# Four GAT layers on 128 graphs: scores of four heads in one matmul, weights prepared during the first graphs, and own tiles for discarded products

## The chip, the cores and the metric

The kernel runs on one core of a Trainium2 chip. The metric is the device time of one execution in microseconds (us). The core has five engines that work side by side, each through its own queue in order: PE (TensorE, matmuls; its weight loads are shown apart as PEld), DVE (VectorE), ACT (ScalarE), POOL (GpSimd) and SP, which here only issues DMA transfers. They wait for one another by semaphores.

## The reference, cut to what matters

`x` is 128 graphs x 128 nodes x 512 features, `adj` 128 x 128 x 128 integers. Four graph attention layers follow one another on every graph; each adds its result to `x`:

```python
h = jnp.maximum(_layernorm(x, axis=-1), 0.0)      # ahead of every layer
x = x + _L0_gnn_ref(h, W, a, adj)                 # and L1, L2, L3
# L0, L1 (L2 mixes h itself, without W):
Wh = h @ W
e = leaky(s_i[:, :, None] + s_j[:, None, :])      # s_i = Wh @ a1, s_j = Wh @ a2
attention = softmax(where(adj > 0, e, -big)); y = act(attention @ Wh)
# L3: two GAT layers, first with four heads of 256, then one of 512
xl = (x @ W).reshape(B, N, H, F)
asrc = einsum('bnhf,hf->bnh', xl, a_src); adst = einsum('bnhf,hf->bnh', xl, a_dst)
e = leaky_relu(asrc[:, :, None, :] + adst[:, None, :, :], 0.2)
attn = softmax(where(mask[..., None], e, NEG_INF), axis=1)
out = einsum('bsdh,bshf->bdhf', attn, xl) + bias
```

## The kernel before, in words

One graph has 128 nodes, which are the 128 partitions, so a feature block is one tile of 128x512 and an attention matrix one of 128x128. The kernel names the stages 0, 1, 2 (layers L0 to L2), 3 (L3's layer of four heads) and 4 (its last one).

**Products in two parts.** fp32 matrices are split into a high part of type fp32r and the rest, also fp32r. `product()` (L496 to L500) multiplies a 128-wide chunk by a weight chunk with three matmuls of 512 columns: high by high (L498), high by rest (L499), rest by high (L500). y0 and y1 take four chunks each, prod3a and prod3b (both halves of the four heads) four each, prod4 eight; `mix()` (L503 to L505) does the same with the attention of stages 2 and 4. Transposes (matmuls against `eye`) and the mixes mixT0, mixT1, mix3a and mix3b are plain fp32 matmuls, which the trace shows as 48 pieces a graph.

**Turns.** In `in_turns()` every engine runs 128 + 8 turns. In turn t it does, for each stage, the piece that belongs to graph t - n; g0 is the newest graph, g5 an old one. Inside a turn every engine has an order written out by hand: a long list of `if gN:` blocks with waits. The order on PE, from the start of its turn: the row z4, mixT0, att3's transposes, y1, three chunks of y0, the transposes of h3 (L553), the last chunk of y0, mix3b, att4, mix3a, `score_rows` (L486), the mask's transpose (L586), prod3a and prod3b chunks with `scores` (L491 and L493) between them, stage 4's mix, the eight chunks of prod4 with the transposes z2 (L623), z1 (L633), z0 (L643) and att2 (L652) between them, att1's transpose (L659), stage 2's mix, a chunk of prod3b, mixT1 (L672), a chunk of prod3a.

**Scores of the four heads.** The score of head h between nodes i and j is s[h, i] + d[h, j]. `score_rows` multiplies the transposed h3 by `v3_r`, weights of 16 columns: s and d for four heads, high parts and rests, into 16 rows of `ps_rows3`. ACT copies them to `rows3` as high parts (L749), DVE puts their rests into rows 32 and up (L1118). `scores` then makes the sums of 4 x 128 columns by selecting rows:

```python
pe.matmul(ps_z3[:], rows3[:], sel_r[:, H:2 * H, :], start=True, stop=False)      # L491
for h in range(H):                                                              # L493
    mm = pe.matmul(ps_z3[:, h * P:(h + 1) * P], sel_r[:, h, :], rows3[:], start=False, stop=(h == H - 1))
```

**Scores of stages 0 to 2 and 4.** DVE takes two dot products of h with vectors held in every partition (dots0a at L984, dots0b at L988; L971 and L975 for stage 1, L963 and L967 for stage 2; both inputs lie in SBUF). Such a dot product writes its 128x512 products somewhere: here into the tiles x1, x2 and x3, whose values come later. PE turns the first result into a row, ACT adds and applies leaky (L789 for stage 2, L797 for 1, L816 for 0), DVE masks and takes the maximum, ACT exponentiates, DVE takes the reciprocal (rc2 at L992), ACT scales (attn2 at L808, attn1 at L824), PE transposes.

**Norms and splits on ACT and POOL.** norm0 to norm3 are ACT instructions (L759, L779, L775, L713) behind small POOL instructions. For stage 2 ACT copies h2 to its high part val_hi2 (L804) and POOL subtracts (val_lo2, L891, two inputs in SBUF). On ACT the order is: norm0, corrections for stage 4, leaky3, norm2, norm1, exp3, leaky2, exp2, leaky1, the mask's copy, val_hi2, attn2, exp1, leaky0, att_hi2, attn1, att1's copy, exp0. On DVE: max3, dots2a, dots2b, dots1a, dots1b, max2, dots0a, dots0b, rc2, max1.

**Setup.** `prepare_weights()` (L57 to L200) runs ahead of all that in a block of its own. It loads all weights (8 MB and vectors), splits them (ACT L134, POOL L150), takes the dot products of every weight row with the attention vectors on DVE (L186: 8 of 512 for w0, 8 for w1, 32 of 256 for w3's heads), turns them on PE and copies them; at its end the semaphores are cleared and all engines meet. Then the first x is loaded.

Of the kernel before, what the change touches and what calls it, by code (L numbers as in the profile page):

```python
# [5 lines left out]
ALU = mybir.AluOpType  # L6
ACT = mybir.ActivationFunctionType
# [4 lines left out]
P = 128  # L12
KSEL = 64
LOROW = 32
BIG = 1.0e30
# [4 lines left out]
OLDEST = 8  # L20


class Graph:


    def __init__(self, index, graphs):
        self.index, self.graphs = index, graphs
        self.slot = index % 2
        self.ring = index % 4

# [12 lines left out]
    def dma_count(self, back=0):  # L43
        return 16 * ((self.index - back) // 4 + 1)

# [11 lines left out]
def prepare_weights(nc, consts, dram):  # L57


    (eye, noteye, half, eps, zero, sel_r, w_hi, w_lo, v3_r, v_b, a4_b, bias3, bias4) = consts  # L60
    (w0, a0, w1, a1, wfc, afc, w3, as3, ad3, b3, w4, as4, ad4, b4, ident, sel) = dram
    H, FH = as3.shape
    F, HF = w3.shape
    O = wfc.shape[0]
    C = F // P
    NR = 4 * H

    with ExitStack() as ctx:
# [12 lines left out]
        afc_f = sb("afc", [O, 2])
        sel_f = sb("sel", [KSEL] + list(sel_r.shape)[1:])
        a_b = {0: sb("a0", [P, 2 * F]), 1: sb("a1", [P, 2 * F]), 3: sb("a3", [P, 2 * HF])}
        v_f = {0: sb("v0", [P, C, 2]), 1: sb("v1", [P, C, 2]), 2: sb("v2", [P, C, 2]), 3: sb("v3", [P, C, 2 * H])}
        junk = sb("junk", [P, 2, F])
        vfc = ctx.enter_context(nc.psum_tensor("setup_vfc", [P, C, 2], F32))
        v_row = [ctx.enter_context(nc.psum_tensor(f"setup_vrow{k}", [P, F], F32)) for k in range(6)]

        consts_loaded, biases_loaded = sem("consts_loaded"), sem("biases_loaded")
        w_loaded = {r: sem(f"w{r}_loaded") for r in SPLIT}  # L90
        a_loaded = {r: sem(f"a{r}_loaded") for r in SPLIT}
        hi_ready, lo_ready = sem("hi_ready"), sem("lo_ready")
# [1062 lines left out]
```

## Time and profile before

| what | value |
|---|---|
| median of three executions | 3320.06 us (3319.61 to 3322.35) |
| profiled execution: own time, span | 3323.44 us, 3321.4 us |
| PE busy | 3217.2 us (97%), 17824 instructions |
| PEld busy | 2669.4 us (80%) |
| DVE busy | 2597.2 us (78%) |
| ACT busy | 2466.9 us (74%) |
| POOL busy | 1501.5 us (45%) |
| last-ended chain | PE 96%, DVE 1%, ACT 1% |
| PE's granted clock | 0.988 of full on average |

A share of busy time is an average over the whole span. In a timeline a row is one instruction with its start, its duration and, in brackets, how long the engine had been idle before and what ended that. Matmuls are pipelined: the recorded end of one lies behind the start of the next, so times between starts are the ones to add. `sb_` names are tiles in SBUF, `ps_bank` any bank of PSUM.

### The profile page before, as it was taken

Reading aid. Unit: us, or ns where it says so; the run is one execution under the profiler, and the core shown is the slowest. Engines: PE = TensorE matmul, PEld = TensorE weight load, DVE = VectorE, ACT = ScalarE, POOL = GpSimd, SP = SyncE. Lnnn points to the kernel's source line nnn. Section 1 sums busy time; section 2 is a strip of 40 time slices with the busy share of each in tenths; the row PEclk is TensorE's granted clock in tenths of the full one; section 3 lists DMA queues with packets and bytes.
Section 4 is the critical chain, followed back from the end, with each engine's and each line's share of the span. In section 5 each row is a group of like instructions: output and inputs, shape, how many; then the busy total and the mean of one; then the engine's idle time right before and its main releaser. Section 6 shows DMA issues by size and latency. Waiting matters only on the chain.

```text
span 3321.4 us, 56190 instructions
## 1 busy us (share of the span) xinstructions
PE 3217.2 (97%) x17824; PEld 2669.4 (80%) x17824; DVE 2597.2 (78%) x8295; ACT 2466.9 (74%) x6412; POOL 1501.5 (45%) x2828
## 2 busy tenths in 40 slices
PE   1799999999999999999999999999999999999997
PEld 1688888888888888888888888888888888888886
DVE  6578878878878878878878878878878878878875
ACT  2577777777777777777777777777777777777774
POOL 3344444444444444444444444444444444444442
PEclk7899999999999999999999999999999999999999
DMA  3000000000000000000000000000000000000000
GB/s 133 14 23 26 23 26 26 22 26 25 23 26 25 23 26 26 22 26 26 23 26 26 23 26 26 23 26 26 22 26 26 22 27 25 23 26 26 22 21 16
DMA packets 59719, 89.20 MB, mean 27 GB/s; under 512 B 6464, under 2 KB 22976, under 8 KB 59424
## 3 DMA queue, kind: packets, MB, share of 16 engines
q1 hardware_dynamic: 59424, 85.62, 7.8%
q8 instruction: 142, 2.33, 0.3%
q14 instruction: 153, 1.25, 0.1%
HBM read 52.04 MB, written 33.55 MB: 26 GB/s over the span
## 4 chain that ended last, share of the span: by engine, by line
PE 96%; DVE 1%; ACT 1%; POOL 0%; issue 0%; DMA 0%; SPq 0%; DVEq 0%
PE ps_bank L498 22%; PE ps_bank L500 22%; PE ps_bank L499 22%; PE ps_bank L515 4%; PE ps_bank L672 4%; PE ps_bank L562 3%; PE ps_bank L573 3%; PE ps_bank L503 2%; PE ps_bank L486 2%; PE ps_bank L504 2%; PE ps_bank L505 2%; PE ps_bank L553 2%; PE ps_bank L522 2%; PE ps_bank L493 2%; PE ps_bank L659 1%; PE ps_bank L491 1%
## 5 line engine op out<-in xcount | busy, mean ns | idle before, releaser
L891 POOL TENSOR_TENSOR sb_val_lo<-sb_h,sb_val_hi 128x512 fp32r<-128x512 f32 x128 | 164.8, 1288 | 812.0 <-ACT sb_val_hi L804 812.0
L498 PE MATMUL ps_bank<-sb_w_hi,sb_hT_hi 128*128 128x512 f32 x1024 | 434.3, 424 | 0.0
L498 PE MATMUL ps_bank<-sb_w_hi,sb_mix_hi 128*128 128x512 f32 x1024 | 429.4, 419 | 1.6 <-DVE sb_mix_lo L1076 1.4
L499 PE MATMUL ps_bank<-sb_w_lo,sb_mix_hi 128*128 128x512 f32 x1024 | 407.1, 398 | 0.0
L500 PE MATMUL ps_bank<-sb_w_hi,sb_mix_lo 128*128 128x512 f32 x1024 | 406.4, 397 | 0.0
L500 PE MATMUL ps_bank<-sb_w_hi,sb_hT_lo 128*128 128x512 f32 x1024 | 405.7, 396 | 0.0
L499 PE MATMUL ps_bank<-sb_w_lo,sb_hT_hi 128*128 128x512 f32 x1024 | 404.0, 395 | 0.0
L1093 DVE TENSOR_TENSOR sb_hT_lo<-ps_bank,sb_hT_hi 128x512 fp32r<-128x512 f32 x128 | 88.6, 692 | 379.6 <-ACT sb_hT_hi L725 379.6
L853 POOL TENSOR_TENSOR sb_h<-sb_x,sb_h 128x512 f32<-128x512 f32 x128 | 165.3, 1292 | 318.8 <-ACT sb_h L717 318.8
L709 ACT ACTIVATE sb_h<-ps_bank 128x512 f32<-128x512 f32 x128 | 76.7, 599 | 217.1 <-PE ps_bank L500 217.1
L498 PE MATMUL ps_bank<-sb_w_hi,sb_h_hi_b 128*128 128x512 f32 x512 | 232.7, 455 | 0.0
L500 PEld LDWEIGHTS ps_bank<-sb_w_hi,sb_mix_lo 128*128 128x128 f32 x1024 | 193.5, 189 | 48.0
L500 PEld LDWEIGHTS ps_bank<-sb_w_hi,sb_hT_lo 128*128 128x128 f32 x1024 | 193.2, 189 | 47.2
L899 POOL TENSOR_TENSOR sb_h<-sb_x,sb_h 128x512 f32<-128x512 f32 x128 | 164.8, 1287 | 132.2 <-ACT sb_h L840 132.2
L498 PEld LDWEIGHTS ps_bank<-sb_w_hi,sb_mix_hi 128*128 128x128 f32 x1024 | 194.0, 189 | 37.3 <-DVE sb_mix_lo L1076 1.7
L499 PEld LDWEIGHTS ps_bank<-sb_w_lo,sb_mix_hi 128*128 128x128 f32 x1024 | 194.5, 190 | 35.0
L499 PEld LDWEIGHTS ps_bank<-sb_w_lo,sb_hT_hi 128*128 128x128 f32 x1024 | 194.3, 190 | 29.8
L498 PEld LDWEIGHTS ps_bank<-sb_w_hi,sb_hT_hi 128*128 128x128 f32 x1024 | 194.3, 190 | 29.1
L498 PE MATMUL ps_bank<-sb_w_hi,sb_h_hi_a 128*128 128x512 f32 x512 | 212.6, 415 | 0.0
L500 PE MATMUL ps_bank<-sb_w_hi,sb_h_lo_a 128*128 128x512 f32 x512 | 204.1, 399 | 0.0
L499 PE MATMUL ps_bank<-sb_w_lo,sb_h_hi_a 128*128 128x512 f32 x512 | 203.1, 397 | 0.0
L500 PE MATMUL ps_bank<-sb_w_hi,sb_h_lo_b 128*128 128x512 f32 x512 | 203.1, 397 | 0.0
(194 smaller groups left out, 10407.8 us busy)
## 6 DMA issues: line engine op xcount, KB each, us to landing
sb_x<-in_x SPq DMA_DIRECT2D x128, 256.0 KB, 2.6
out<-sb_x SPq DMA_DIRECT2D x128, 256.0 KB, 2.2
sb_adj_i<-in_adj SPq DMA_DIRECT2D x128, 64.0 KB, 1.7
setup_w<-in_w SPq DMA_DIRECT2D x2, 2048.0 KB, 17.5
setup_w<-in_w SPq DMA_DIRECT2D x2, 1024.0 KB, 9.3
setup_a<-in_a SPq DMA_DIRECT2D x2, 512.0 KB, 6.7
setup_a<-in_as SPq DMA_DIRECT2D x1, 512.0 KB, 10.7
setup_a<-in_ad SPq DMA_DIRECT2D x1, 512.0 KB, 12.0
```

What stands on the lines that cost most here:

```text
L498: pe.matmul(dst[:], a, wh[:, k, q * F:(q + 1) * F], start=(k == 0), stop=False)
L499: pe.matmul(dst[:], a, wl[:, k, q * F:(q + 1) * F], start=False, stop=False)
L500: return pe.matmul(dst[:], b, wh[:, k, q * F:(q + 1) * F], start=False, stop=(k == n - 1))
L515: mm = pe.matmul(ps_mixT0[:, c * P:(c + 1) * P], h0[:, c * P:(c + 1) * P], sc0[:], start=True, stop=True)
L562: mm = pe.matmul(ps_mix3b[:, f * P:(f + 1) * P], val3b[:, f * P:(f + 1) * P], att3[:, 2 + f // 2, :], start=True, stop=True)
L573: mm = pe.matmul(ps_mix3a[:, f * P:(f + 1) * P], val3a[:, f * P:(f + 1) * P], att3[:, 0 + f // 2, :], start=True, stop=True)
L672: mm = pe.matmul(ps_mixT1[:, c * P:(c + 1) * P], h1[:, c * P:(c + 1) * P], att1[:], start=True, stop=True)
L709: act.activation(h1[:], ps_y1[:], ACT.Relu, scale=-1.0).then_inc(neg1_done, 1)
L853: pool.tensor_tensor(h1[:], x1[:, g3.slot, :], h1[:], ALU.add).then_inc(resid1_done, 1)
L891: pool.tensor_tensor(val_lo2[:], h2[:], val_hi2[:].bitcast(F32), ALU.subtract).then_inc(val2_lo_done, 1)
L899: pool.tensor_tensor(h2[:], x2[:, g3.slot, :], h2[:], ALU.add).then_inc(resid2_done, 1)
L1093: dve.tensor_tensor(hT_lo3[:], ps_hT3[:], hT_hi3[:].bitcast(F32), ALU.subtract).then_inc(hT3_lo_done, 1)
```

## The change

It has three parts, and with them new orders of all five queues and other partners in the eight PSUM banks.

**One matmul for the scores.** `v3_r` has 72 columns: d at columns 0 to 7 (high parts, rests), s at 64 to 71, zeros between. ACT copies the high parts to two tiles (`rows` from row 64, `stat` from row 0), DVE puts the rests 32 rows further, POOL multiplies `rows`, repeated for four heads, by a pattern `pat` of zeros and ones, into `mov`. PE then multiplies once.

**Setup inside the turns.** `prepare_weights` is gone. Its loads, splits and dot products stand in the queues as `if gN and gN.first:` blocks, in turns 0 to 5, and land in tiles that are not yet needed: x3 (w0, then half of w3, then half of w4), val3a, val3b, sc3, att3, bias3, a4_b, x2. Where a tile is used again the load waits for its last reader.

**Own tiles.** The discarded products of the dot products for stages 0 to 2 go to `junk_a` and `junk_b`, not to x1, x2, x3; the wait for the store of four graphs ago moves from dots2a to the sum that makes x3.

The turns are cut elsewhere: mixT0, y0 and what follows belong to the turn of z0 (g0 instead of g1), so there are 128 + 7. The semaphores of x and adj loads go by slot of two. The cyclic order on PE, from its new start: prod4 chunk 0, mask, prod4 chunks 1 to 3, z2, prod4 chunk 4, prod3b chunks 1 and 2, z1, prod4 chunks 5 and 6, z0, att2, prod4 chunk 7, prod3a chunk 3, att1, stage 2's mix, mixT1, prod3b chunk 3, mixT0, att3, z4, y1, y0, h3's transposes, mix3b, att4, mix3a, score_rows, prod3b chunk 0, prod3a chunk 0, stage 4's mix, prod3a chunk 1, the scores, prod3a chunk 2. On ACT: ..., leaky3, norm2, norm1, exp3, leaky2, norm0, val_hi2, exp2, leaky1, the mask's copy, attn2, exp1, leaky0, att_hi2, attn1, att1's copy, exp0. DVE keeps its order of dots2, dots1, max2, dots0, rc2, max1. On SP the load of x for graph t stands in turn t behind the store of graph t - 7.

The diff, cut to its core:

```diff
+                if g2:                                                        # PE
+                    pe.wait_ge(d3_lo_done, g2.count())
+                    pe.wait_ge(s3_spread_done, g2.count())
+                    pe.matmul(ps_z3[:], stat[:], mov[:].rearrange("p h n -> p (h n)"), start=True, stop=True).then_inc(z3_sum_done, 1)
...
-                        mm = pe.matmul(ps_rows3[0:NR, 0:P], v3_r[:, c, :], part[:, c * P:(c + 1) * P],
+                        mm = pe.matmul(ps_rows3[0:SROW + 2 * H, 0:P], v3_r[:, c, :], part[:, c * P:(c + 1) * P],
...
+                if g3:                                                        # POOL
+                    pool.wait_ge(s3_lo_done, g3.count())
+                    pool.tensor_tensor(mov[:], rows[:].rearrange("p (o n) -> p o n", o=1).bitcast(F32).broadcast_to([P, H, P]), pat[:], ALU.mult).then_inc(s3_spread_done, 1)
...
+                if g2:                                                        # ACT
+                    act.wait_ge(rows3_sum_done, g2.count())
+                    act.activation(rows[SROW:SROW + 2 * H, :], ps_rows3[SROW:SROW + 2 * H, 0:P], ACT.Copy)
+                    act.activation(stat[0:2 * H, :], ps_rows3[0:2 * H, 0:P], ACT.Copy).then_inc(d3_hi_done, 1)
...
+                if g3:                                                        # DVE
+                    dve.wait_ge(d3_hi_done, g3.count())
+                    dve.tensor_tensor(rows[SROW + R:SROW + R + 2 * H, :], ps_rows3[SROW:SROW + 2 * H, 0:P], rows[SROW:SROW + 2 * H, :].bitcast(F32), ALU.subtract).then_inc(s3_lo_done, 1)
+                    dve.tensor_tensor(stat[R:R + 2 * H, :], ps_rows3[0:2 * H, 0:P], stat[0:2 * H, :].bitcast(F32), ALU.subtract).then_inc(d3_lo_done, 1)
...
+                if g0:                                                        # ACT, moved behind leaky2
+                    act.wait_ge(shift0_done, g0.count())
+                    act.activation(h0[:], x0[:, g0.slot, :], ACT.Relu, scale=rstd0[:, g0.slot, :], bias=nm0[:, g0.slot, :]).then_inc(norm0_done, 1)
+                if g2:
+                    act.activation(val_hi2[:], h2[:], ACT.Copy).then_inc(val2_hi_done, 1)
...
-                    dve.tensor_tensor_reduce(x1[:, g1.slot, :], h0[:], v0_b[:, 1, :], 1.0, 0.0, ALU.mult, ALU.add, s0[:, g1.slot, 1:2]).then_inc(dots0b_done, 1)
+                    dve.tensor_tensor_reduce(junk_b[:], h0[:], v_b[0][:, 1, :], 1.0, 0.0, ALU.mult, ALU.add, s0[:, g0.slot, 1:2]).then_inc(dots0b_done, 1)
...
+                if g0:                                                        # PE
+                    pe.wait_ge(attn0_done, g0.count())
+                    if g0.has_past(3):
+                        pe.wait_ge(val3a_bias_done, g0.count(back=3))
...
+                if g2 and g2.first:                                           # SP, one of 26 such blocks
+                    sp.wait_ge(v3_dots_done, 32)
+                    sp.wait_ge(pool_setup_done, 7)
+                    sp.dma_start(x3[:], in_chunks(w4)[:, 0:4, :]).then_inc(w4x_load_done, 16)
...
+                if g1 and g1.first:                                           # ACT, ahead of the mask's copy
+                    act.wait_ge(w4x_load_done, 16)
+                    act.activation(w_hi[4][:, 0:4, :], x3[:], ACT.Copy).then_inc(act_setup_done, 1)
...
+                if g1 and g1.first:                                           # DVE, turn 1, behind mix_lo0
+                    dve.wait_ge(w3_loaded, 64)
+                    dve.wait_ge(rows3_loaded, 32)
+                    score_vectors_of_heads(v3_dots_done)
```

`score_vectors_of_heads` issues 32 dot products of 256 columns, each with a wait for the one before the last; `score_vectors` issues 8 of 512 in the same way, for w0 at the start of turn 0 and for w1 behind layer 1's bn_stats in DVE's turn 0.

## Rows read from the trace of the kernel before

**Rows 1.** The windows: PE, PEld, DVE, ACT and POOL busy, then PEclk, DMA share, GB/s.

```profile
0.00:60.00 60.00, 7.51 (x32) 6.62 (x32) 48.88 (x102) 15.49 (x12) 29.20 (x12) 0.87 0.48 168
166.00:3237.00 3071.00, 3071.00 (x17137) 2552.66 (x17136) 2447.81 (x7877) 2357.38 (x6160) 1417.11 (x2711) 1.00 0.08 25
```

**Rows 2.** Timeline of PE, score_rows of two graphs: start us, us, instruction.

```profile
1194.91 0.22 PE L486 MATMUL ps_bank<-sb_hT_hi,sb_v_r 128*16 128x128 f32 x1
1194.97 0.22 PE L486 MATMUL ps_bank<-sb_hT_lo,sb_v_r 128*16 128x128 f32 x1
...
1219.83 0.22 PE L486 MATMUL ps_bank<-sb_hT_hi,sb_v_r 128*16 128x128 f32 x1
```

**Rows 3.** Timeline of PE, thirteen matmuls and a transpose.

```profile
1199.35 0.39 PE L505 MATMUL ps_bank<-sb_val_hi,sb_att_lo 128*128 128x512 f32 x1
...
1202.38 0.27 PE L623 MATMUL ps_bank<-sb_eye,sb_s 128*128 128x128 f32 x1
...
1202.72 0.40 PE L499 MATMUL ps_bank<-sb_w_lo,sb_h_hi_a 128*128 128x512 f32 x1
```

**Rows 4.** Timeline of PE, scores and the product behind.

```profile
1197.50 0.39 PE L491 MATMUL ps_bank<-sb_sel_r,sb_rows 128*128 128x512 f32 x1
...
1198.41 0.39 PE L499 MATMUL ps_bank<-sb_w_lo,sb_hT_hi 128*128 128x512 f32 x1
```

**Rows 5.** Groups of instructions on PEld, shapes apart: x count, busy us, mean ns.

```profile
L493 PEld LDWEIGHTS ps_bank<-sb_rows,sb_sel_r 128*128 128x128 f32 x512 | 76.7, 190 | 11.3
...
L486 PEld LDWEIGHTS ps_bank<-sb_hT_lo,sb_v_r 128*16 128x16 f32 x512 | 49.4, 96 | 1.6
```

**Rows 6.** Timeline of PE around the transpose of att1.

```profile
1206.79 0.40 PE L500 MATMUL ps_bank<-sb_w_hi,sb_h_lo_b 128*128 128x512 f32 x1
1207.15 0.33 PE L659 MATMUL ps_bank<-sb_eye,sb_sc 128*128 128x128 f32 x1
...
1207.55 0.40 PE L504 MATMUL ps_bank<-sb_val_lo,sb_att_hi 128*128 128x512 f32 x1
```

**Rows 7.** Timelines of ACT, DVE and POOL in the same turn.

```profile
1199.52 0.81 ACT L779 ACTIVATE sb_h<-sb_x,sb_nm,sb_rstd 128x512 f32<-128x512 f32 x1
1200.23 0.39 ACT L784 ACTIVATE sb_sc<-sb_sc,sb_mn 128x128 f32<-128x128 f32 x1
...
1202.69 0.34 ACT L789 ACTIVATE ps_bank<-ps_bank,sb_s 128x128 f32<-128x128 f32 x1 [0.82 <-PE ps_bank L623]
...
1204.63 0.63 ACT L804 ACTIVATE sb_val_hi<-sb_h 128x512 fp32r<-128x512 f32 x1
...
1203.43 0.69 DVE L984 CUSTOM_DVE_ANT_0 sb_x<-sb_h,sb_v_b 128x512 f32<-128x512 f32 x1
...
1204.16 0.69 DVE L988 CUSTOM_DVE_ANT_0 sb_x<-sb_h,sb_v_b 128x512 f32<-128x512 f32 x1
...
1205.34 1.29 POOL L891 TENSOR_TENSOR sb_val_lo<-sb_h,sb_val_hi 128x512 fp32r<-128x512 f32 x1 [6.37 <-ACT sb_val_hi L804]
```

**Rows 8.** Timeline of ACT, copy of the score rows.

```profile
1195.64 0.25 ACT L749 ACTIVATE sb_rows<-ps_bank 16x128 fp32r<-16x128 f32 x1
```

**Rows 9.** Timelines of DVE and POOL in the setup.

```profile
9.29 0.69 DVE L186 CUSTOM_DVE_ANT_0 setup_junk<-setup_w,setup_a 128x512 f32<-128x512 f32 x1 [9.29 <-DMA setup_w<-in_w]
...
12.56 4.93 POOL L150 TENSOR_TENSOR sb_w_lo<-setup_w,sb_w_hi 128x2048 fp32r<-128x2048 f32 x1
...
13.06 4.99 DVE L186 CUSTOM_DVE_ANT_0 setup_junk<-setup_w,setup_a 128x512 f32<-128x512 f32 x1
...
26.79 9.13 POOL L150 TENSOR_TENSOR sb_w_lo<-setup_w,sb_w_hi 128x4096 fp32r<-128x4096 f32 x1 [4.40 <-ACT sb_w_hi L134]
...
27.16 9.31 DVE L186 CUSTOM_DVE_ANT_0 setup_junk<-setup_w,setup_a 128x512 f32<-128x512 f32 x1
```

**Rows 10.** The chain that ended last, first turns: start us, us, what.

```profile
74.68 0.80 PE ps_bank L498
...
89.71 2.07 PE ps_bank L672 x8
```

More of the change, by code:

```diff
@@ L477, in _ @@
+                if g1 and g1.first:
+                    sp.dma_start(val3b[:], in_chunks(w3)[:, 2, 1 * F:2 * F]).then_inc(w3_loaded, 16)
             in_turns(B, turn)
@@ new lines, in turn @@
+                if g3:
+                    pe.wait_ge(attn3_done, g3.count())
+                    for h in range(H):
+                        mm = pe.transpose(ps_att3[:, h * P:(h + 1) * P], sc3[:, h, :], eye[:])
+                    mm.then_inc(att3_turn_done, 1)
+                if g4:
+                    pe.wait_ge(dots4b_done, g4.count())
+                    if g4.has_next(3):
+                        pe.wait_ge(mixT1_lo_done, g4.count(back=-3))
+                    pe.transpose(ps_z4[:, 0:P], s4[:, g4.slot, 0:1].broadcast_to([P, P]), eye[:]).then_inc(z4_row_done, 1)
@@ new lines, in turn @@
+                if g2:
+                    pe.wait_ge(norm3_done, g2.count())
+                    if g2.has_past(2):
+                        pe.wait_ge(max4_done, g2.count(back=2))
+                    for c in range(C):
+                        mm = pe.transpose(ps_hT3[:, c * P:(c + 1) * P], h3[:, c * P:(c + 1) * P], eye[:])
+                    mm.then_inc(h3_turn_done, 1)
+                if g3:
+                    pe.wait_ge(val3b_bias_done, g3.count())
+                    pe.wait_ge(att3_copy_done, g3.count())
+                    if g3.has_next(3):
+                        pe.wait_ge(mask_self_done, g3.count(back=-3))
+                    for f in range(C):
+                        mm = pe.matmul(ps_mix3b[:, f * P:(f + 1) * P], val3b[:, f * P:(f + 1) * P], att3[:, 2 + f // 2, :], start=True, stop=True)
+                    mm.then_inc(mix3b_done, 1)
@@ new lines, in turn @@
+                if g4:
+                    pe.wait_ge(exp4_done, g4.count())
+                    pe.transpose(ps_att4[:, 0:P], sc4[:], eye[:]).then_inc(att4_turn_done, 1)
+                if g3:
+                    if g3.has_next(3):
+                        pe.wait_ge(y0_done, g3.count(back=-3))
+                    for f in range(C):
+                        mm = pe.matmul(ps_mix3a[:, f * P:(f + 1) * P], val3a[:, f * P:(f + 1) * P], att3[:, 0 + f // 2, :], start=True, stop=True)
+                    mm.then_inc(mix3a_done, 1)
@@ L761, in turn @@
+                if g1 and g1.first:
+                    act.activation(v_b[2][:, 1, :], ps_v2b[:], ACT.Copy)
+                if g1 and g1.first:
+                    act.activation(v_b[1][:, 1, :], ps_v1b[:], ACT.Copy)
                 if g4:
@@ L842, in _ @@
+                if g3:
+                    act.wait_ge(neg3a_done, g3.count())
+                    act.activation(val3a[:], val3a[:], ACT.Exp, scale=-1.0).then_inc(eluexp3a_done, 1)
             in_turns(B, turn)
@@ L909, in turn @@
+                if g0 and g0.first:
+                    pool.wait_ge(consts_loaded, 48)
+                    pool.tensor_scalar(noteye[:], eye[:], -1.0, 1.0, ALU.mult, ALU.add)
                 if g0:
@@ new lines, in turn @@
+                if g1 and g1.first:
+                    dve.memset(stat[:].bitcast(F32), 1.0)
+                    dve.memset(rows[0:SROW].bitcast(F32), 1.0)
+                    dve.memset(rows[SROW:P].bitcast(F32), 0.0)
+                    dve.memset(v3_r[:].bitcast(F32), 0.0)
+                if g5:
+                    dve.wait_ge(mix4_done, g5.count())
+                    dve.wait_ge(x3_bias_done, g5.count())
+                    dve.scalar_tensor_tensor(out=x3[:, g5.ring, :], in0=ps_y4[:], scalar=rc4[:, g5.slot, :], in1=x3[:, g5.ring, :], op0=ALU.mult, op1=ALU.add).then_inc(out_sum_done, 1)
```

1050 lines of the change are left out of this document (581 added, 469 removed).

## The prediction

> **What bounds the kernel now.** First the busy times of the page, which put PE at 97% of the span. An average hides the ends, so the windows come next: from 166 to 3237 us PE is busy for all of 3071 us at full clock, DVE for 2448 and ACT for 2357; from 0 to 60 us PE has 7.5 us of work [rows 1]. So the span has a long middle that goes by PE's instructions, and a start that goes by other engines. The middle holds 17137 of PE's instructions, 139 to a graph: 123 turns. The timeline of PE gives a turn: the third matmul of score_rows starts at 1194.91 for one graph and at 1219.83 for the next, 24.92 us [rows 2]. Recorded ends of matmuls overlap, so I count from start to start. Thirteen fp32r matmuls of 512 columns lie between 1199.35 and 1202.38, 0.233 us each. A single transpose costs 1202.72 - 1202.38 less one product, 0.107 us [rows 3].
>
> **The middle: PE.** The change removes the four matmuls at L493. With L491 in front and one product behind they take 1197.50 to 1198.41; less that product 0.68 us [rows 4]. The new single matmul of 512 columns is like L491, 0.23 us. Saved: 0.45 us a turn.
>
> score_rows keeps its eight matmuls, but their weights widen from 16 to 72 columns. No row shows 72. With 16 columns one follows the next in 0.06 us [rows 2]; with 128 (L493) in (0.68 - 0.23) / 4 = 0.11 us. Bounds for eight: 0 and +0.40 us. The weight loads last 96 ns with 16 columns and 190 ns with 128 [rows 5], 0.84 ns a column, so 72 columns move in 60 ns, the time in which one matmul follows the other anyway. I take +0.02 us. The Trainium skill (TensorE: Matmul & The Clock Gate, LDWEIGHTS) has P / 1.2 ns for P columns; by it too eight loads would add about nothing, and the trace agrees with its slope.
>
> PE waits today for the transpose of att1: due at 1207.02 (1206.79 + 0.23), it starts at 1207.15 and the second matmul behind it at 1207.55, 0.06 us later than behind the transpose of rows 3 [rows 6]. That is 0.19 us a turn. In the new order a whole product of prod3a (0.70 us) stands ahead of it, and the chain to attn1 has some 0.4 us to spare. Saved: 0.19 us. The other 48 fp32 pieces and 78 fp32r matmuls stay, in another order. Floor of the new turn: 24.92 - 0.45 - 0.19 + 0.02 = 24.30 us.
>
> **The middle: the others.** POOL gets the spread, one multiplication of 128x512: 1.29 us as val_lo2's [rows 7]. It is busy for 1417 of 3071 us [rows 1], so its volume is free; its date is rival 2. ACT's copy of the score rows (0.25 us [rows 8]) and DVE's correction come in two pieces; both engines have 5 us free in a turn. Discarded products go to junk_a and junk_b: DVE writes as much as before, and the wait for the store of four graphs ago moves to x3's sum, with that store long done: 0. The x load stands, as today, behind the store of seven graphs ago and a turn ahead of its use, the adjacency load too: 0. The bias of val3a becomes a condition of mixT0, with 0.3 us to spare.
>
> I laid out the new queues of ACT and DVE around PE's slots by these durations. One place does not fit. On ACT norm0 (h0) now follows leaky2, and val_hi2 follows norm0 at once; today val_lo2 starts on POOL at 1205.34, 0.5 us behind the end of dots0b [rows 7]. Count from the start of z2's transpose. ACT starts leaky2 at 0.31 (1202.38 to 1202.69). It takes 0.34 us, and ACT starts the next instruction some 0.08 us ahead of a recorded end: norm0 from 0.57 to 1.38 (0.81, as L779). DVE runs dots0a from 1.42 and would run dots0b 0.73 later, at 2.15, as 1203.43 to 1204.16. ACT runs val_hi2 from 1.28 (0.71 behind norm0's start, as L779 to L784), to end 0.63 later, at 1.91; POOL starts val_lo2 within 0.08 of that, while dots0a still runs, and about 0.2 us ahead of dots0b [rows 7].
>
> The setup shows what follows. Its dot products at L186 have both inputs in SBUF, as dots0b has; they take 0.69 us. POOL starts a subtraction at 12.56, and the dot product that DVE starts at 13.06 takes 4.99. POOL starts one at 26.79, and the dot product of 27.16 takes 9.31 [rows 9]. One more dot product was running on DVE as POOL came in: the waiting POOL got in ahead of DVE's next. And it let DVE in 0.13 us before its own recorded end (12.56 + 4.93 = 17.49 against 13.06 + 4.99 - 0.69 = 17.36). The Trainium skill (SBUF — State Buffer, its two physically separate sides) says that a DVE instruction with two SBUF inputs and a GpSimd one that reads SBUF exclude each other for the whole instruction; the trace agrees, and by that rule a turn is the 25.01 us below, without it 24.30.
>
> The price: POOL's 1.29 us from 1.95, begun a little late, let dots0b in at 3.2, to end at 3.9. The reciprocal ends 0.1 behind, ACT's scaling takes 0.4 and the way to PE 0.06 to 0.1 (estimates from like hand-overs): the transpose att2 can start at 4.45. PE reaches it 15 matmuls and three transposes behind z2's start: 15 x 0.233 + 3 x 0.107 = 3.82. With 0.06 for the refill, as at att1, PE loses 0.70 us. Bounds: 0 (rival 1), and 0.9 if val_lo2 begins anew behind dots0a. The turn is 24.30 + 0.71 = 25.01 us, 0.09 more than now: in 123 turns +12 us.
>
> **The start.** Today the first product of layer 0 starts at 74.68 and mixT1 of graph 0 at 89.71 [rows 10]. In the new kernel the first weights land as early as now, 9.3 us [rows 9]. Laid out: dots of layer 0 from 9.3 to 18.7 (with POOL's 4.9 us in between), layer 1's to 28.5 (with POOL's four subtractions of 1.3), z0 30, mixT0 33, its copy behind the copy of half a w3, first product of layer 0 near 36: 38 us earlier. Nearly half of it is lost in turn 1. The 32 dot products of the heads (0.35 us each, 11 us) stand in DVE's queue behind mix_lo0; with POOL's 4.9 and four times 1.3 us between them they end near 56. Only then come layer 1's bn_stats, norm1 at 59, and ACT waits behind leaky1 until 62.5 for the 1 MB of w4 whose load waits for those dot products. mixT1 starts near 67 instead of 89.7: 23 us. The ramp turns and the drain have latency chains that now hold norm0, val_hi2 and the blocked dots0b, and one of w4's subtractions: 6 us back, an estimate. I take -17 us; bounds 0 and -38.
>
> **The sum.** The profiled execution took 3323.4 us with its span of 3321.4; the median, 3320.1, is 3.4 less. 3323.4 + 12 - 17 = 3318, by the median 3315 us.
>
> **Rivals.**
> 1. *DVE gets the port first.* For it: POOL's lead is 0.2 us, in the setup it was 0.37 and 0.50, and my layout of ACT may be off by as much. Then val_lo2 only ends 0.7 us later, with mix2 due a microsecond after. -0.62 x 123 = -76: 3320 - 76 - 17 = 3227 us.
> 2. *The spread comes late* (the other side). Between score_rows and the new matmul stand 12 matmuls, 2.8 us. ACT's two copies (0.4 by 0.25 each, overlapped [rows 8]), DVE's first correction (0.3), POOL's 1.29 and the hand-overs (0.4) need 2.4 to 2.5, if bn_stats of x1, ahead of them on DVE and waiting for POOL, does not hold them up. It decides from a delay of 0.3 us; each further 0.1 is 12 us. With 0.2 us and the collision: 3315 + 25 = 3340 us.
> 3. *72 columns load like 128:* +0.38 x 123 = 47 us: 3362 with the collision, 3274 without.
> 4. *The start gains nothing,* as its last weights come only after the heads' dot products: 3332 us with the collision.
>
> **How the numbers follow.** Forecast (collision, start gains some 17 us): 0.58, its own range 3295 to 3332. Rival 1: 0.28, rival 2: 0.06, rivals 3 and 4: 0.04 each. A measurement tells about 0.2%, 7 us: faster is below 3313, slower above 3327. The forecast lies 0.15% below the median, and its case splits into 0.26 faster, 0.19 same, 0.13 slower. Rival 1 is faster; the others give 0.02, 0.02 and 0.10. Sums: 0.56, 0.21, 0.23. The range must hold both main cases: 3220 to 3336.
>
> **What the profile after would show.** dots0b at a mean near 1.7 us instead of 0.69 with POOL's val_lo2 over it, PE waiting 0.6 us or so a turn for ACT's scaling of sc2, a turn of 25.0 us: forecast. A turn of 24.3 and dots0b at 0.69: rival 1. The new matmul waiting for POOL: rival 2. Starts in score_rows over 0.07 us apart: rival 3. The wait before att1's transpose should be gone, and mixT1 of graph 0 should start near 67 us. What would make all of it wrong is a hand-over that I laid out as early and that is late: the slacks are 0.2 to 0.5 us.

## The result, and the profile of the changed kernel

The changed kernel takes 3301.83 us (median of 5, 3300.9 to 3304.3), the kernel before on the same chip 3322.35 us (median of 5, 3319.6 to 3324.2): a ratio of 0.994, 95% interval 0.9927 to 0.9956. The prediction was 3315 us in a range of 3220 to 3336. The gain is 20.5 us, where 5 were forecast. That lies below the 3313 from which the prediction counts a result as faster, to which it gave 0.56. The profiled execution took 3304.32 us with a span of 3302.5.

The windows of the changed kernel (PE, PEld, DVE, ACT and POOL busy):

```profile
0.00:60.00 60.00, 16.01 (x56) 12.87 (x56) 47.02 (x127) 17.79 (x28) 28.31 (x31) 0.72 0.43 147
166.00:3237.00 3071.00, 3045.77 (x16624) 2505.87 (x16623) 2619.08 (x7994) 2397.37 (x6276) 1568.66 (x2832) 1.00 0.08 25
```

Against [rows 1], PE has work in the start now (16 us instead of 7.5 in the first 60) and gaps in the middle: 25 us of 3071, where it had none. DVE is busy 171 us longer in the middle. Both lead to one place. The group of DVE's second dot product of layer 0 (dots0b), and the list of what PE's weight loads wait for:

```profile
L1376 DVE CUSTOM_DVE_ANT_0 sb_junk_b<-sb_h,sb_v_b 128x512 f32<-128x512 f32 x128 | 212.6, 1661 | 4.4
```

```profile
PEld ps_bank L571 <- DVE sb_s L1376: 68.9, 128, 9.0
PEld ps_bank L575 <- ACT sb_sc L813: 47.5, 126, 0.4
```

dots0b lasts 1.66 us instead of the 0.69 of [rows 7], in all graphs but one (119 of the 171 us are 123 times that difference), and 126 times PE waits for ACT's scaling of sc2. The timelines of ACT, DVE and POOL in one turn show why:

```profile
1205.47 0.81 ACT L790 ACTIVATE sb_h<-sb_x,sb_nm,sb_rstd 128x512 f32<-128x512 f32 x1
1206.18 0.62 ACT L793 ACTIVATE sb_val_hi<-sb_h 128x512 fp32r<-128x512 f32 x1
...
1208.83 0.40 ACT L813 ACTIVATE sb_sc<-sb_sc,sb_rc 128x128 f32<-128x128 f32 x1 [0.88 <-DVE sb_rc L1380]
...
1206.31 0.69 DVE L1372 CUSTOM_DVE_ANT_0 sb_junk_a<-sb_h,sb_v_b 128x512 f32<-128x512 f32 x1 [0.22 <-ACT sb_h L790]
...
1207.05 1.67 DVE L1376 CUSTOM_DVE_ANT_0 sb_junk_b<-sb_h,sb_v_b 128x512 f32<-128x512 f32 x1
...
1208.65 0.15 DVE L1380 RECIPROCAL sb_rc<-sb_sm 128x1 f32<-128x1 f32 x1
...
1206.88 1.29 POOL L1076 TENSOR_TENSOR sb_val_lo<-sb_h,sb_val_hi 128x512 fp32r<-128x512 f32 x1 [4.26 <-ACT sb_val_hi L793]
```

ACT's copy val_hi2 (L793) stands right behind norm0 (L790) and releases POOL's val_lo2 (L1076) at 1206.88, 0.17 us ahead of dots0b. The 1.67 us of dots0b are its own 0.69 and 0.98 of standing still. The reciprocal and the scaling come after it. And PE in the same turn, from z2's transpose (L547):

```profile
1204.90 0.27 PE L547 MATMUL ps_bank<-sb_eye,sb_s 128*128 128x128 f32 x1
...
1208.38 0.40 PE L478 MATMUL ps_bank<-sb_w_hi,sb_h_lo_b 128*128 128x512 f32 x1
1208.78 0.32 PE L571 MATMUL ps_bank<-sb_eye,sb_s 128*128 128x128 f32 x1
1209.29 0.33 PE L575 MATMUL ps_bank<-sb_eye,sb_sc 128*128 128x128 f32 x1 [0.19 <-ACT sb_sc L813]
1209.38 0.48 PE L476 MATMUL ps_bank<-sb_w_hi,sb_h_hi_b 128*128 128x512 f32 x1
...
1210.62 0.39 PE L478 MATMUL ps_bank<-sb_w_hi,sb_hT_lo 128*128 128x512 f32 x1
1210.85 0.27 PE L588 MATMUL ps_bank<-sb_eye,sb_sc 128*128 128x128 f32 x1
1210.88 0.48 PE L490 MATMUL ps_bank<-sb_val_hi,sb_att_hi 128*128 128x512 f32 x1
```

z0's transpose (L571) was due at 1208.61 (1208.38 + 0.23) and starts 0.17 us late; att2's (L575), due 0.11 behind it, starts 0.51 behind it, another 0.40 late; and the matmul behind that one follows in 0.09 instead of the 0.02 to 0.03 of the undisturbed L547 and L588. That makes 0.63 us. The wait ahead of att1's transpose (L588), which [rows 6] had, is gone: it starts 0.23 us behind a product and the mix 0.03 us behind it.

The other shapes are as forecast. The new score matmul (L703) between two of the products, and the weights of 72 columns in the third and fourth matmul of score_rows (L497), with the third of the next graph:

```profile
1201.05 0.40 PE L703 MATMUL ps_bank<-sb_mov,sb_stat 128*128 128x512 f32 x1
1201.29 0.39 PE L476 MATMUL ps_bank<-sb_w_hi,sb_hT_hi 128*128 128x512 f32 x1
...
1222.75 0.23 PE L497 MATMUL ps_bank<-sb_hT_hi,sb_v_r 128*72 128x128 f32 x1
1222.82 0.23 PE L497 MATMUL ps_bank<-sb_hT_lo,sb_v_r 128*72 128x128 f32 x1
...
1247.66 0.23 PE L497 MATMUL ps_bank<-sb_hT_hi,sb_v_r 128*72 128x128 f32 x1
```

The new matmul takes 0.24 us and waits for nothing (POOL's spread starts at 1199.45, lasts 1.30 and so ends 0.30 us ahead of it); score_rows goes in steps of 0.065 us; the turn is 24.91 us in these rows, 24.92 before [rows 2]. Over 122 turns of the middle, from the first matmul of score_rows of one graph to that of another, it is 24.920 us (151.02 to 3191.30), before, over the same graphs, 24.910 (173.38 to 3212.46). So the middle gives nothing; by these rows it costs 1.2 us. The gain is all from the start: mixT1 of the first graph begins at 64.11 instead of 89.71, 25.6 us earlier, score_rows of the first graph at 101.13 instead of 123.28, 22 us earlier, that of the last at 3265.53 instead of 3284.14, 18.6 us earlier, and the spans differ by 18.9. The chain of work that ended last, in its first turns:

```profile
28.84 6.67 DMA sb_att<-in_w
35.85 2.40 DVE sb_h L1142
...
43.45 1.40 DVE sb_h L1142
...
54.74 0.61 DVE sb_st L1304
...
57.02 0.82 ACT sb_h L776
...
60.21 1.82 ACT sb_w_hi L805
...
64.11 2.08 PE ps_bank L601 x8
```

The heads' dot products (L1142) hold it from 35.85 to 54.2, then bn_stats of layer 1, norm1 at 57.0, the high part of w4 on ACT, and mixT1 of graph 0 at 64.1, where [rows 10] had 89.7. The first product of layer 0 has started at 34.91 by the timeline of PE (before at 74.68).

### The profile page after: what moved, and what is told of

It reads as the page before. It is cut to its first block, busy times and chain, and to the rows that moved or that the text cites. A ratio compares the mean times of both kernels' runs of the same rounds, so it can differ in the third digit from the quotient of the medians.

```text
span 3302.5 us, 55578 instructions
## 1 busy us (share of the span) xinstructions
PE 3194.0 (97%) x17312; PEld 2624.6 (79%) x17312; DVE 2768.2 (84%) x8429; ACT 2512.0 (76%) x6552; POOL 1662.8 (50%) x2967
## 4 chain that ended last, share of the span: by engine, by line
PE 80%; DVE 8%; ACT 6%; issue 4%; POOL 1%; DMA 0%; DVEq 0%; SPq 0%; ACTq 0%
PE ps_bank L476 17%; PE ps_bank L478 17%; PE ps_bank L477 17%; PE ps_bank L680 4%; PE ps_bank L601 4%; PE ps_bank L669 3%; PE ps_bank L612 3%; DVE sb_junk_b L1376 3%; ACT sb_h L790 3%; DVE sb_junk_a L1372 3%; PE ps_bank L497 2%; PE ps_bank L491 2%; PE ps_bank L490 2%; PE ps_bank L492 2%; PE ps_bank L660 2%
## 5 line engine op out<-in xcount | busy, mean ns | idle before, releaser
L1076 POOL TENSOR_TENSOR sb_val_lo<-sb_h,sb_val_hi 128x512 fp32r<-128x512 f32 x128 | 164.6, 1286 | 540.9 <-ACT sb_val_hi L793 540.9
L476 PE MATMUL ps_bank<-sb_w_hi,sb_hT_hi 128*128 128x512 f32 x1024 | 421.5, 412 | 0.0
L476 PE MATMUL ps_bank<-sb_w_hi,sb_mix_hi 128*128 128x512 f32 x1024 | 417.1, 407 | 2.0 <-DVE sb_mix_lo L1211 1.5
L1092 POOL TENSOR_TENSOR sb_h<-sb_x,sb_h 128x512 f32<-128x512 f32 x128 | 164.5, 1285 | 281.0 <-ACT sb_h L853 281.0
L1088 POOL TENSOR_TENSOR sb_sc<-sb_sc,sb_rc 128x512 f32<-128x512 f32 x128 | 133.4, 1042 | 331.1 <-DVE sb_rc L1172 331.1
L1275 DVE SCALAR_TENSOR_TENSOR sb_x<-ps_bank,sb_h 128x512 f32<-128x512 f32 x128 | 88.6, 692 | 160.0 <-POOL sb_h L1006 160.0
L1376 DVE CUSTOM_DVE_ANT_0 sb_junk_b<-sb_h,sb_v_b 128x512 f32<-128x512 f32 x128 | 212.6, 1661 | 4.4
```

The source lines that it names most:

```text
L476: pe.matmul(dst[:], a, wh[:, k, q * F:(q + 1) * F], start=(k == 0), stop=False)
L1076: pool.tensor_tensor(val_lo2[:], h2[:], val_hi2[:].bitcast(F32), ALU.subtract).then_inc(val2_lo_done, 1)
L1088: pool.tensor_tensor(sc3[:], sc3[:], rc3[:, g3.slot, :].rearrange("p (h o) -> p h o", o=1).broadcast_to([P, H, P]), ALU.mult).then_inc(att ...
L1092: pool.tensor_tensor(h2[:], x2[:, g2.slot, :], h2[:], ALU.add).then_inc(resid2_done, 1)
L1376: dve.tensor_tensor_reduce(junk_b[:], h0[:], v_b[0][:, 1, :], 1.0, 0.0, ALU.mult, ALU.add, s0[:, g0.slot, 1:2]).then_inc(dots0b_done, 1)
```

## The experiments

**Is it the collision?** My theory: POOL's val_lo2, a fraction of a microsecond ahead of dots0b, holds DVE up and costs PE 0.6 us a turn. Rivals: something else keeps the turn at 24.9 (the score rows, the weight loads), or it is ACT's new order itself. Four kernels ran on one chip, beside the kernel before at 3322.74 us. The first adds a wait:

```diff
 pool.wait_ge(val2_hi_done, g2.count())
+if g0:
+    pool.wait_ge(dots0b_done, g0.count())
 pool.tensor_tensor(val_lo2[:], h2[:], val_hi2[:].bitcast(F32), ALU.subtract).then_inc(val2_lo_done, 1)
```

> The changed kernel with one wait more: POOL's subtraction val_lo2 starts only when DVE's second dot product of layer 0 (dots0b) is done; ScalarE's order stays as changed. If the collision of the two is what eats the gain of the middle: dots0b back to 0.69 us, its end about 1.0 us earlier in the turn, no wait of PE ahead of z0 and of the second transpose, turn 24.3 instead of 24.91 us, and 0.6 x 124 = 75 us less, 3228 us. Rival A (something else holds the turn at 24.9, such as the score rows' spacing or the supply of the weights): dots0b short, turn still 24.8 to 24.9, 3290 to 3302 us. Rival B (val_lo2 is now late for the mix of layer 2): a new wait of PE at that mix, turn 24.5 to 24.9.

Measured: 3225.07 us (3223.29 to 3225.73), ratio to the kernel before 0.9705 (0.9691 to 0.9718). The turn is 24.300 us over 122. The group of dots0b (here L1378) and, from one turn, PE and POOL:

```profile
L1378 DVE CUSTOM_DVE_ANT_0 sb_junk_b<-sb_h,sb_v_b 128x512 f32<-128x512 f32 x128 | 89.6, 700 | 4.4
```

```profile
1203.71 0.27 PE L571 MATMUL ps_bank<-sb_eye,sb_s 128*128 128x128 f32 x1
1203.82 0.27 PE L575 MATMUL ps_bank<-sb_eye,sb_sc 128*128 128x128 f32 x1
...
1202.99 1.29 POOL L1078 TENSOR_TENSOR sb_val_lo<-sb_h,sb_val_hi 128x512 fp32r<-128x512 f32 x1 [5.25 <-DVE sb_s L1378]
```

z0 and att2 follow each other in 0.11 us with nothing lost, and the mix that needs val_lo2 does not wait. All 77 us come from one wait that keeps two instructions apart. While val_lo2 runs here, from 1202.99 to 1204.28, DVE runs an instruction of another kind beside it:

```profile
1203.25 0.75 DVE L1398 SCALAR_TENSOR_TENSOR sb_x<-ps_bank,sb_rc,sb_x 128x512 f32<-128x512 f32 x1
```

One of its inputs lies in PSUM, and it takes 0.75 us, against 0.74 in the changed kernel, where POOL has nothing beside it. So it is not any work on both engines at once that costs the time; the dot products, which it stretches, have both inputs in SBUF.

The second kernel adds no wait and moves the copy on ACT back:

```diff
-if g2:      # behind norm0
-    act.activation(val_hi2[:], h2[:], ACT.Copy).then_inc(val2_hi_done, 1)
 ...
 if g2:
     act.wait_ge(recip2_done, g2.count())
     act.activation(sc2[:], sc2[:], ACT.Copy, scale=rc2[:, g2.slot, :]).then_inc(attn2_done, 1)
+if g2:
+    act.activation(val_hi2[:], h2[:], ACT.Copy).then_inc(val2_hi_done, 1)
```

> The changed kernel with ScalarE's copy val_hi2 moved back from right behind norm0 to right behind the scaling of layer 2's attention, so that POOL is released after dots0b without any added wait. Collision theory: dots0b 0.69 us, turn about 24.3 us, about 3228 us, as with the added wait. If it was the place of the copy on ScalarE itself that cost something (it holds up the exponential of layer 2 by 0.5 us), this one comes out faster than the added wait by up to 0.2 us a turn (25 us). Rival A as before: 3290 to 3302 us.

Measured: 3233.05 us (3232.28 to 3233.83), ratio 0.9729 (0.9715 to 0.9742), turn 24.348 us, dots0b 0.70 us. Two ways to keep POOL away give the same but for 0.05 us a turn, and that is lost, not won, by the copy's later place; the copy's place on ACT had cost nothing of its own. In one turn stage 2's mix starts 0.07 us behind att1's transpose (1210.33 - 1210.26) instead of 0.02, and val_lo2 has ended only 0.15 us ahead of it (1208.88 + 1.30 = 1210.18): it is probably the last to come now, which no run isolates.

The third moves the copy the other way, ahead of norm0:

```diff
+if g2:
+    act.activation(val_hi2[:], h2[:], ACT.Copy).then_inc(val2_hi_done, 1)
 if g0:
     act.wait_ge(shift0_done, g0.count())
     act.activation(h0[:], x0[:, g0.slot, :], ACT.Relu, ...).then_inc(norm0_done, 1)
-if g2:
-    act.activation(val_hi2[:], h2[:], ACT.Copy).then_inc(val2_hi_done, 1)
```

> The changed kernel with val_hi2 moved the other way, ahead of norm0 on ScalarE. POOL's val_lo2 then starts about 0.7 us earlier (near 1206.2 of the profiled turn) and ends near 1207.4; norm0 ends 0.5 us later, near 1206.8. Collision theory: the first dot product dots0a meets POOL now and shows about 1.2 us, dots0b is back to 0.69 us, and the pair ends near where it ended (8.7 of the turn), so that the time changes little: 3290 to 3306 us. If only dots0b in that very place were sensitive, the time would fall to about 3240 us.

Measured: 3309.79 us (3308.37 to 3310.2), ratio 0.9959 (0.9947 to 0.9972), turn 24.958 us; 4 us above the range's top. The timelines of DVE (dots0a L1372, dots0b L1376) and POOL in one turn:

```profile
1209.21 1.18 DVE L1372 CUSTOM_DVE_ANT_0 sb_junk_a<-sb_h,sb_v_b 128x512 f32<-128x512 f32 x1 [0.74 <-ACT sb_h L793]
...
1210.43 0.69 DVE L1376 CUSTOM_DVE_ANT_0 sb_junk_b<-sb_h,sb_v_b 128x512 f32<-128x512 f32 x1
...
1208.55 1.30 POOL L1076 TENSOR_TENSOR sb_val_lo<-sb_h,sb_val_hi 128x512 fp32r<-128x512 f32 x1 [3.55 <-ACT sb_val_hi L789]
```

The wait has moved to the first dot product, 1.18 us as expected, and the end of the pair has hardly moved: DVE's reciprocal behind it starts 3.78 us behind z2's transpose (1211.05 - 1207.27), 3.75 in the changed kernel (1208.65 - 1204.90). It is no property of dots0b: whichever comes second stands.

The fourth puts the collision into the kernel before, with one line moved:

```diff
+if g2:
+    act.activation(val_hi2[:], h2[:], ACT.Copy).then_inc(val2_hi_done, 1)
 if g2:
     act.wait_ge(max2_done, g2.count())
     act.activation(sc2[:], sc2[:], ACT.Exp, ...).then_inc(exp2_done, 1)
 ...
-if g2:      # behind the mask's copy
-    act.activation(val_hi2[:], h2[:], ACT.Copy).then_inc(val2_hi_done, 1)
```

> The kernel before with only val_hi2 moved on ScalarE, ahead of the exponential of layer 2, so that POOL's val_lo2 starts at about 1203.7 of the profiled turn, while dots0a runs, and takes the lead over dots0b (1204.16). Collision theory: dots0b goes from 0.69 to about 1.6 us and ends near 1205.6; z0 was due at 1205.41, so PE waits 0.3 us there, and att1, late by 0.19 us already, is late by 0.2 to 0.4; turn 25.2 to 25.4 instead of 24.92, 3357 to 3382 us. If the collision costs PE nothing: within 3 us of the kernel before.

Measured: 3392.31 us (3391.09 to 3393.53), ratio 1.0208 (1.0194 to 1.0222), turn 25.444 us. Slower by 0.53 us a turn and 70 us in all, above the 35 to 60 that I had expected: z0 was to lose 0.3 us and loses 0.48. DVE's dots0b (L988), POOL and z0's transpose (L643):

```profile
1201.55 1.65 DVE L988 CUSTOM_DVE_ANT_0 sb_x<-sb_h,sb_v_b 128x512 f32<-128x512 f32 x1
...
1201.04 1.61 POOL L891 TENSOR_TENSOR sb_val_lo<-sb_h,sb_val_hi 128x512 fp32r<-128x512 f32 x1 [4.68 <-ACT sb_val_hi L792]
...
1203.27 0.32 PE L643 MATMUL ps_bank<-sb_eye,sb_s 128*128 128x128 f32 x1 [0.31 <-DVE sb_s L988]
```

z0 was due at 1202.79 (0.23 behind the product of 1202.56) and is late by 0.48; the matmul behind it follows in 0.08 instead of 0.03, and together that is the 0.53. So the collision costs PE time in either kernel; how much depends on when PE comes to z0 and att2. POOL comes while dots0a runs, 0.51 us ahead of dots0b, and its record is longer by 0.32 us, the time that it waited itself.

**Who goes first?** The forecast's strongest rival had DVE first. A delay of POOL by one small operation tests it without any wait:

```diff
 pool.wait_ge(val2_hi_done, g2.count())
+pool.tensor_tensor(delay[:], eps[:], half[:], ALU.pow)
 pool.tensor_tensor(val_lo2[:], h2[:], val_hi2[:].bitcast(F32), ALU.subtract).then_inc(val2_lo_done, 1)
```

> The changed kernel with a small operation of its own on POOL (a power of one column, 0.55 us in the trace) between the arrival of val_hi2 and the subtraction val_lo2; no wait is added and no order changed. POOL then asks at about 1207.4 of the profiled turn, 0.35 us after dots0b has begun (1207.05) instead of 0.17 us before it. If whoever comes first keeps the access and the other waits: dots0b 0.69 us, val_lo2 starts or ends later by some 0.3 us, turn 24.3, 3225 to 3240 us. If POOL gets in whenever it comes: dots0b is stretched all the same, and later in time, 3300 to 3330 us.

Measured: 3222.04 us (3218.82 to 3225.84), ratio 0.9696 (0.9682 to 0.9711), turn 24.301 us. DVE's dots0b (L1378) and POOL in one turn:

```profile
1203.34 0.69 DVE L1378 CUSTOM_DVE_ANT_0 sb_junk_b<-sb_h,sb_v_b 128x512 f32<-128x512 f32 x1
...
1203.18 0.55 POOL L1077 TENSOR_TENSOR sb_delay<-sb_eps,sb_half 128x1 f32<-128x1 f32 x1 [4.27 <-ACT sb_val_hi L794]
1203.69 1.49 POOL L1078 TENSOR_TENSOR sb_val_lo<-sb_h,sb_val_hi 128x512 fp32r<-128x512 f32 x1
```

POOL now comes 0.35 us behind dots0b, and it is POOL that waits: 1.49 us instead of 1.29, which harms nobody. Half a microsecond of extra work on POOL, in each of 128 graphs, makes the kernel 80 us faster. The Trainium skill (SBUF — State Buffer, section SBUF: two separate sides) says that of the two the one that starts first keeps the shared pair of ports for the whole instruction; the rows agree in both orders, save for the last 0.14 us, in which POOL (1206.88 + 1.29 = 1208.17) has already let dots0b go (1207.05 + 1.67 - 0.69 = 1208.03). In the other order it is the same 0.14: val_lo2's own 1.29 us begin at 1203.89 (1203.69 + 1.49 - 1.29), dots0b ends at 1204.03.

**The sizes of PE's terms.** With the collision gone PE has no gap in the middle, so every instruction added shows in full. All are made from the kernel pool_waits; these runs and it lay on three chips, on which the kernel before took 3322.7 to 3323.4 us. One adds the shape that the change took away:

```diff
+for h in range(H):
+    pe.matmul(ps_z3[:, h * P:(h + 1) * P], stat[:], mov[:, h, :], start=True, stop=True)
 pe.matmul(ps_z3[:], stat[:], mov[:].rearrange("p h n -> p (h n)"), start=True, stop=True).then_inc(z3_sum_done, 1)
```

> The changed kernel with POOL's added wait (3225 us, PE without gaps in the middle), and in front of the one new score matmul four of 128 columns with the same operands, into the same bank, which the new one overwrites: the shape of the four that the change took away. By the rows of before (four at 0.11 us) each graph costs 0.45 us more, 58 us in all: 3283 us. If such matmuls are hidden between their neighbours, less than 20 us.

Measured: 3285.87 us (3284.88 to 3286.33), ratio 0.9888 (0.9872 to 0.9905), turn 24.766: 0.466 us a turn and 61 us in all. The timeline of PE there:

```profile
1218.34 0.56 PE L704 MATMUL ps_bank<-sb_mov,sb_stat 128*128 128x128 f32 x4
1218.73 0.45 PE L705 MATMUL ps_bank<-sb_mov,sb_stat 128*128 128x512 f32 x1
1219.02 0.39 PE L476 MATMUL ps_bank<-sb_w_hi,sb_hT_hi 128*128 128x512 f32 x1
```

Four in 0.39 us, and the 512-column matmul behind them takes 0.29 instead of 0.24: short matmuls cost the next one something too.

The next widens the matrix of the score rows:

```diff
-v3_r = sb("v3_r", [P, C, SROW + 2 * H], F32R)
+v3_r = sb("v3_r", [P, C, P], F32R)
 ...
-mm = pe.matmul(ps_rows3[0:SROW + 2 * H, 0:P], v3_r[:, c, :], part[:, c * P:(c + 1) * P],
+mm = pe.matmul(ps_rows3[:, 0:P], v3_r[:, c, :], part[:, c * P:(c + 1) * P],
```

> The changed kernel with POOL's added wait, and the matrix of the score rows 128 columns wide instead of 72 (the 56 more are zeros, and their rows of the result are read by nobody), so that each of the eight weight loads of a graph is as long as those of the other matmuls. If the spacing of these short matmuls goes by the weight load: from 0.065 to 0.107 us each, as the 128-column transposes of the trace, 0.34 us a turn, 43 us in all, 3268 us. If it goes by the 128 columns that are moved: no change, 3225 us within 4.

Measured: 3269.91 us (3268.43 to 3272.56), ratio 0.9841 (0.9826 to 0.9856), turn 24.661: 0.36 us a turn, 45 us. The last one makes the matrix narrower (SCOL = 32, `v3_r` of SCOL + 2 * H columns, the eight rows of the second group read at SCOL):

> The changed kernel with POOL's added wait, and the matrix of the score rows 40 columns wide instead of 72 (the second group of eight begins at column 32; the copies put it where it was). Spacings in the traces: 0.060 us with 16 columns, 0.065 with 72, 0.110 with 128. If the 0.065 is already set by the load's width: 0.060, 8 x 0.005 x 124 = 5 us less, 3220 us. If both ends near a floor of the matmul itself: within 2 us of 3225.

Measured: 3222.30 us (3220.23 to 3224.52), ratio 0.9695 (0.9682 to 0.9709), turn 24.278. Two neighbours of score_rows with 128, and with 40 columns:

```profile
1210.54 0.27 PE L497 MATMUL ps_bank<-sb_hT_hi,sb_v_r 128*128 128x128 f32 x1
1210.65 0.28 PE L497 MATMUL ps_bank<-sb_hT_lo,sb_v_r 128*128 128x128 f32 x1
```

```profile
1192.22 0.22 PE L498 MATMUL ps_bank<-sb_hT_hi,sb_v_r 128*40 128x128 f32 x1
1192.28 0.22 PE L498 MATMUL ps_bank<-sb_hT_lo,sb_v_r 128*40 128x128 f32 x1
```

Steps of 0.06 us with 16 and 40 columns, 0.065 with 72, 0.11 with 128, always with the same 128 columns moved: below some width it is free, above it sets the pace. The recorded weight loads grow all the way, 96, 116, 145 and 192 ns. But the width of the weights is also the number of rows that a matmul writes, and these runs change both together: that it is the load, and not the writing, is argued and not shown. The 0.022 us a turn between 72 and 40 are 2.7 us, less than the intervals of the two ratios can tell apart; the turns show it.

**The start.** Two kernels, again from pool_waits. One shortens the heads' dot products from 256 to 16 elements (the score vectors of layer 3 are then sums over a part of the weights):

```diff
+W = 16
 ...
-dve.tensor_tensor_reduce(h3[:, n % 2 * FH:(n % 2 + 1) * FH], half_chunks[2 * c + h // 2][:, h % 2 * FH:(h % 2 + 1) * FH],
-                         a[k][:, h * FH:(h + 1) * FH], ...)
+dve.tensor_tensor_reduce(h3[:, n % 2 * FH:n % 2 * FH + W], half_chunks[2 * c + h // 2][:, h % 2 * FH:h % 2 * FH + W],
+                         a[k][:, h * FH:h * FH + W], ...)
```

> The changed kernel with POOL's added wait, and the 32 dot products that make the heads' score vectors at the start run over 16 elements instead of 256 (so the score vectors of layer 3 are sums over a part of the weights). If these dots gate the start, as the first graphs' trace has it (they run from 35.9 to 54.2, and norm1 of the first graph waits for moments that stand behind them): they end near 43 to 46, and the whole is 8 to 11 us shorter, 3215 us. If the loads of the last layer's weights or the preparation on POOL take over at once: less than 3 us.

Measured: 3219.12 us (3218.27 to 3220.69), ratio 0.9688 (0.9673 to 0.9702): 6 us less, below the 8 to 11. The dots end at 41.4, 13 us earlier; mixT1 of graph 0 starts at 58.72 instead of 64.46. What took over, on POOL:

```profile
49.15 1.26 POOL L1051 TENSOR_TENSOR sb_w_lo<-sb_att,sb_w_hi 128x512 fp32r<-128x512 f32 x1
...
50.77 0.55 POOL L1064 TENSOR_TENSOR sb_rstd<-sb_ve,sb_half 128x1 f32<-128x1 f32 x1
```

The last of four subtractions for layer 3's weights stands ahead of the small operations of layer 1's moments. So norm1 starts at 51.63 instead of 57.37 in pool_waits, and the other 7 us that the dots are earlier are not used. The other kernel holds the first product of layer 0 back:

```diff
+if g0.first:
+    pe.wait_ge(v3_dots_done, 32)
 product(ps_y0, mix_hi0, mix_lo0, 0, w_hi[0], w_lo[0], 0, 0, 4)
```

> The changed kernel with POOL's added wait, and PE's first product of layer 0 of the first graph held until the heads' dots are done (near 54.3 instead of 34.9: 19.4 us of the lead that the change gives are taken back at this place alone). If all of the lead counts: 19 us more, 3244 us. If the chain behind it has slack against the other preparations: POOL's sum x1 comes near 62.5, its four subtractions for layer 3's weights (1.3 us each) still stand ahead of the moments of layer 1, so norm1 of graph 0 moves from 57.0 to about 71, 14 us, and the whole to about 3239 us. If the dots and the loads hide it: less than 3 us.

Measured: 3234.64 us (3233.21 to 3235.67), ratio 0.9732 (0.9718 to 0.9745). The product of PE after the wait, and mixT1 of graph 0:

```profile
49.54 0.76 PE L476 MATMUL ps_bank<-sb_w_hi,sb_mix_hi 128*128 128x512 f32 x1 [15.98 <-DVE sb_v_f L1146]
...
72.50 2.07 PE L601 MATMUL ps_bank<-sb_att,sb_h 128*128 128x128 f32 x8 [0.37 <-ACT sb_att L835]
```

I had put the hold 19 us late; it was 14.3 (49.54 against 35.26 in pool_waits), since POOL's subtractions no longer met the dots and these ended at 49.5. Of those 14.3 us mixT1 shows 8.0 and the time 9.6. So 5 to 6 us of that lead are worth nothing, and the rest counts.

## Why the prediction was right, and where its sizes were off

- **PE's terms.** Floor of the turn forecast 24.30 us; with the collision removed it is 24.300. The four matmuls at L493 were put at 0.45, adding four like them costs 0.466. The wait at att1 is gone; its 0.19 is what remains of the sum, no run isolates it. 72 columns were put at +0.02: the steps in the rows (0.065 instead of 0.060) would make 0.04, but 40 columns have the step of 16, and from 40 to 72 the turn grows by 0.022. Right, shown by pool_waits, four_more and the width runs.
- **The collision.** The layout of the queues was the heart of the forecast, and it held: behind z2's start POOL was to come at 1.95 us and dots0b at 2.15, and they come at 1.98 (1206.88 - 1204.90) and 2.15 (1207.05 - 1204.90). So the order was reckoned and not guessed, though it hung on less than 0.2 us. dots0b's 1.7 us (1.66) and the place where PE pays were right too. The size is the term that was off: 0.70 us forecast (0.71 in the sum), 24.920 - 24.300 = 0.62 measured. Behind z2's start dots0b was to end at 3.9 and att2 to start at 4.45; they do so at 3.82 (1207.05 + 1.67 - 1204.90) and 4.39, 0.57 behind att2's due 3.82. The forecast had all of the loss at att2; 0.17 of it falls already at z0, whose own input dots0b makes, which changes nothing in the sum. These few hundredths, times 123, turned +12 us of the middle into +1. That is two thirds of the 15 us between forecast gain and measured gain.
- **The rival "DVE gets the port first"** had its price right to 5 us (3227; pool_waits 3225, pool_later 3222). It did not happen, by 0.17 us: pool_later, half a microsecond later on POOL, is that rival made real. With a margin that small a chance of 0.28 for it was no exaggeration.
- **The rival "the spread comes late"** did not happen: L703 waits for nothing in the middle, with 0.30 us between POOL's end and its start. **"72 columns load like 128"** did not either; its price of 47 us is confirmed by rows_128_wide (45 us).
- **The start.** The first weights, laid out for 9.3 us, are there at 7.75, where DVE's first dot product starts. First product of layer 0 near 36 (34.9), dots of the heads until 56 (54.2), norm1 at 59 (57.0), mixT1 near 67 (64.1). The wait for w4's load to 62.5 did not come: the load, issued at 54.3, took 5.7 us to land, and ACT's copy began at 60.1 behind leaky1. So the lead at mixT1 is 25.6 us instead of 23. The forecast then gave 6 us back in ramp and drain, an estimate without a row. Measured, the lead is 22.2 us at the first score_rows and 18.6 at the last, 7.0 less than at mixT1; 1.2 of that belong to the turn, 5.8 to ramp and drain. The start and end are worth 20 us by the profiled spans and 22 by the medians instead of 17: the other third of the miss. start_held shows that a part of the lead is swallowed by the heads' dots; short_dots shows that they gate it and that POOL is next.
- **The range.** 3220 to 3336 us held two cases that lie 88 us apart, so that the result lies in it says little. What speaks for the forecast is its case's own range, 3295 to 3332, and the signs that it named: dots0b at 1.66 us with val_lo2 over it, PE waiting for ACT's scaling of sc2, no wait ahead of att1.
- **The parts put at nothing** (own tiles for discarded products, loads moved) were not tried one by one. That the floor came out at 24.300 leaves no room for a cost of theirs in the middle; a gain there that other parts paid for is not excluded.

## What to carry to other kernels

When an operation is moved on one engine, lay out what it releases on the others, to a tenth of a microsecond: here a copy on ACT that now runs 1.28 us behind z2's transpose, not 2.25 [rows 7], let POOL start 0.17 us ahead of a DVE instruction on the critical way, and that took back all of the 0.6 us a turn that PE had saved. If an instruction that is not urgent, on one engine, can meet an urgent one on the other, make it wait for that one, or give its engine other work first, where it has the time to run later. And look for such a pair in the profile by a mean duration that is longer than that of its twins (1661 ns beside 700).

## What the runs showed that was not expected

- The step of short matmuls depends on the width of their weights (and with it on the rows that they write) only from somewhere between 40 and 72 columns on: 0.06, 0.06, 0.065 and 0.11 us with 16, 40, 72 and 128 columns, 128 columns moved each time.
- A 512-column matmul behind four short ones takes 0.05 us longer (0.29 instead of 0.24); the forecast's 0.45 for the four had it inside.
- An engine's own wait for the other is inside its recorded time, on both sides: POOL's val_lo2 shows 1.49 and 1.61 us where DVE was first, 1.29 where it was not. The lists of waits show none of it: DVE counts as busy while it stands.
- In the start, the heads' dot products of 256 elements follow each other in 0.35 us alone and in 1.40 us while POOL subtracts.
